# A transformer layer stack on one core: the projection joined with the attention, the softmax division moved into it

## The chip, the core and the metric
The kernel runs on one core of a Trainium2 chip. The metric is device time in microseconds (us), from start to end of the program, as the median of several runs; lower is better. Engines: TensorE (PE, its weight loads PEld), VectorE (DVE), ScalarE (ACT), GpSimd (POOL), and SyncE (SP), which here issues most DMAs.

## What is computed
Two layers over x of shape 2 x 2048 x 256. The change is in the first sublayer of the first layer; what follows (a router with eight experts, a state-space sublayer, a quantized feed-forward) is as before. Cut to what matters:

```
q = (x @ wq.T).reshape(b, s, 4, 4, 16)       # 4 groups of 4 heads, 16 wide
k = (x @ wk.T).reshape(b, s, 4, 16)
v = (x @ wv.T).reshape(b, s, 4, 16)
att = einsum('bsgmd,btgd->bgmst', q, k) / sqrt(16), causal
ctx = einsum('bgmst,btgd->bsgmd', softmax(att), v).reshape(b, s, 256)
x = layernorm(x + ctx @ wo.T)
scores = x @ wr + br ; the best expert's two-layer FFN ; ...
```

## The kernel before
The stages follow one another, each a block of its own with its engines' programs.

*Projection* (`project_phase`, L49). The 4096 tokens are eight segments of 512. TensorE makes q (two blocks of 128 rows), k and v transposed, and v again by rows (`products`, L103). ScalarE and VectorE split q and k into three bf16 parts hi, mid, lo (L130, L152, L135), GpSimd the last (L160); SP stores them to `qk_parts` and `v_rows` in DRAM (`store`, L76).

*Attention* (`attention_phase`, L174). There are eight jobs, one for each batch and group, four heads each. SP loads a job (`load`, L263): 12 DMAs put six pairings of parts on 96 partitions of `qa` and `ka`, one loads `va` (values beside a block of ones, which gives the softmax denominators). There are three sets of these buffers. A job has two halves. In the first, TensorE computes scores row by row only for their maxima (`max_unit`, L315 to L328), 88 units in two PSUM buffers that VectorE reads (L452); `turn` makes the negated maxima into three bf16 rows, which SP carries through DRAM into `qa` (`shift`, L277). In the second, TensorE computes the scores again, transposed and shifted (L345), in 40 steps of four heads, ScalarE takes exps (L399), GpSimd zeroes the causal corners (L426), and TensorE adds up values and denominators (L358). The steps form four quarters of 4, 8, 12 and 16 steps, one for each 512 queries; at a quarter's end ScalarE copies numerators and denominators to `num` (L406) and SP stores them (`store`, L284) undivided.

`schedule` is a list written out before, from costs: it interleaves a job's second half with the next job's 88 maxima. All engines follow it in order. `groups` runs the first job's maxima alone, then the pairs of jobs, six of these in a loop of two rounds with three jobs in each, and at the end the last job's second half alone. SP's program is written out without a loop:

```
load(0, 0)
load(1, 1)
load(2, 2)
def run(jm, je, um, ue):
    if je is not None:
        for q in range(QUADS - 1):
            store(je, q)
    if jm is not None:
        shift(jm, um)
    if je is not None:
        store(je, QUADS - 1)
        if je + NB < NG:
            load(je + NB, ue)
```

The weights and first bias of the experts (8 and 4 MB) and 5 MB of zeroes are moved by ScalarE's queue once the three first jobs are loaded.

*Division and output projection.* `denominators_phase` (L486) gathers all denominators, takes one reciprocal and stores it. `out_project_phase` (L508) loads for each of eight segments the numerators (four groups of 128 rows, of which half are the ones' rows) and the inverses, broadcast by four DMAs; VectorE multiplies (L578), TensorE projects (L644), VectorE adds x and normalizes (L583 to L607), TensorE turns the result (L652) and computes the router's scores (L659).

## Time and profile before

| | us |
|---|---|
| median of 3 runs | 2936.06 (2934.6 to 2937.82) |
| the profiled execution, its own time | 2937.82 |
| span of its profile | 2936.1 |
| TensorE busy | 2240.6 (76%) |
| VectorE busy | 1943.6 (66%) |
| ScalarE busy | 1501.7 (51%) |
| GpSimd busy | 1067.6 (36%) |

The span is the time from the first to the last recorded instruction. A busy share over the whole span mixes stages with different limits, so each stage is read by itself. Of the span the attention takes most up to 1103 us, and what the change leaves alone begins at about 1241 us.

### The profile page before, as it was taken

How to read it: one execution, taken by the hardware profiler on the slowest of the kernel's cores; microseconds unless marked ns; L12 is line 12 of the kernel's file. 1: busy time of each engine (PE TensorE's matmuls, PEld its weight loads, DVE VectorE, ACT ScalarE, POOL GpSimd, SP SyncE). 2: the span in 40 equal slices, each digit the busy share in tenths (PEclk: the TensorE clock that was granted, in tenths of full speed). 3: DMA queues.
4: the chain of work that ended last, by engine and by line, in shares of the span. 5: the costliest groups of instructions: out<-in, count | busy, mean ns of one | idle time of the engine just before them, and what ended most of it. 6: DMA issues, size and time to landing. Idle time of an engine off the chain costs nothing. (4 is left out here: it accounts for less than half of the span.)

```text
span 2936.1 us, 36393 instructions
## 1 busy us (share of the span) xinstructions
PE 2240.6 (76%) x10426; PEld 1005.4 (34%) x10427; DVE 1943.6 (66%) x2208; ACT 1501.7 (51%) x2619; POOL 1067.6 (36%) x939
## 2 busy tenths in 40 slices
PE   7469999899999985709999554567777777786676
PEld 4113333333333224606666321123323333232334
DVE  1578777687787503412222368999989898989981
ACT  3006766666766780102222146586757676766441
POOL 2001101001101100040000146889887878887650
PEclk9559999999999997759999766678888888888888
DMA  6950303303300008660011463434242425152410
GB/s 184 112 244 12 42 6 44 39 8 42 40 10 13 13 8 210 172 228 27 30 32 32 144 209 101 112 74 116 59 122 58 123 58 145 40 145 62 111 43 15
DMA packets 172236, 241.28 MB, mean 82 GB/s; under 512 B 39963, under 2 KB 98811, under 8 KB 171148
## 3 DMA queue, kind: packets, MB, share of 16 engines
q1 hardware_dynamic: 161746, 209.11, 30.1%
q10 hardware_dynamic: 7250, 21.80, 1.9%
q0 software_dynamic: 3072, 8.39, 0.9%
q8 instruction: 74, 1.21, 0.2%
q14 instruction: 94, 0.77, 0.1%
HBM read 171.35 MB, written 67.90 MB: 81 GB/s over the span
## 5 line engine op out<-in xcount | busy, mean ns | idle before, releaser
L452 DVE TENSOR_REDUCE att_mx<-att_mx_ps 128x1 f32<-128x1024 f32 (+5 forms) x704 | 662.1, 978 | 226.5 <-PE att_mx_ps L315 146.5
L399 ACT ACTIVATE att_prob<-att_st_ps 128x512 f32<-128x512 f32 (+3 forms) x1280 | 600.5, 537 | 399.6 <-PE att_st_ps L345 389.5
L1972 POOL TENSOR_TENSOR ssm_h<-ssm_du_s,ssm_b_sb 128x512 f32<-128x512 f32 x512 | 636.2, 1270 | 190.5 <-DVE ssm_hc L1858 134.0
L1802 DVE TENSOR_TENSOR_SCAN ssm_h<-ssm_decay,ssm_carry,ssm_h 128x512 f32<-128x512 f32 x448 | 549.8, 1272 | 54.2 <-POOL ssm_h L1972 39.3
L1673 ACT ACTIVATE ssm_decay<-ssm_delta_s,ssm_a_neg 128x512 f32<-128x512 f32 x512 | 351.0, 688 | 312.1 <-DVE ssm_h L1802 310.8
L328 PE MATMUL att_mx_ps<-att_ka,att_qa 96*128 96x512 bf16 (+3 forms) x1280 | 384.3, 376 | 85.5 <-DVE att_mx L452 49.2
L426 POOL TENSOR_SCALAR_AFFINE_SELECT att_prob<-att_prob 128x512 f32<-128x512 f32 x128 | 81.2, 634 | 940.4 <-ACT att_prob L399 940.4
L345 PE MATMUL att_st_ps<-att_qa,att_ka 99*128 99x512 bf16 (+3 forms) x1280 | 380.3, 353 | 33.3 <-ACT att_prob L399 19.8
L358 PE MATMUL att_acc_ps<-att_prob,att_va 128*32 128x512 f32 (+3 forms) x2560 | 301.3, 542 | 4.9 <-POOL att_prob L426 4.9
L1858 DVE TENSOR_TENSOR ssm_hc<-ssm_h,ssm_c_ps 128x2048 f32<-128x2048 f32 x128 | 290.1, 2266 | 2.4 <-PE ssm_y_ps L1550 1.4
L345 PEld LDWEIGHTS att_st_ps<-att_qa,att_ka 99*128 99x128 bf16 x1280 | 108.6, 97 | 345.6 <-ACT att_prob L399 240.8
L1576 PE MATMUL ssm_f_ps<-ssm_xT,ssmw_w_in 128*128 128x512 f32 x256 | 156.2, 742 | 87.3 <-ACT ssm_sz L1720 47.2
L328 PEld LDWEIGHTS att_mx_ps<-att_ka,att_qa 96*128 96x128 bf16 x1280 | 113.0, 101 | 226.1 <-DVE att_mx L452 133.6
L1550 PE MATMUL ssm_y_ps<-ssm_hc,ssmw_adds 128*32 128x512 f32 x1024 | 168.7, 737 | 14.8 <-DVE ssm_yt L1872 14.8
L1542 PE MATMUL ssm_c_ps<-ssm_bc,ssmw_sel 96*128 96x512 bf16 x128 | 57.8, 452 | 147.7 <-DVE ssm_hc L1858 147.5
L932 DVE TENSOR_TENSOR moe_hb<-moe_h_ps,moe_b 128x1024 f32<-128x1024 f32 x39 | 47.8, 1225 | 168.9 <-PE moe_h_ps L856 168.9
L1655 PE MATMUL ssm_fy_ps<-ffnw_w,ssm_hid 128*128 128x256 f32 x512 | 149.3, 446 | 7.7 <-ACT ssm_hid L1783 7.7
L1646 PE MATMUL ssm_g_ps<-ssm_x3T,ffnw_w 128*128 128x512 f32 x256 | 138.8, 669 | 18.1 <-ACT ssm_hid L1783 13.3
L874 PE MATMUL moe_y_ps<-moe_w,moe_hT 128*128 x624 | 144.4, 384 | 6.2 <-issue 5.6
L856 PE MATMUL moe_h_ps<-moe_w,moe_xT 128*128 x312 | 142.6, 600 | 0.6 <-ACT moe_xT L901 0.6
L1655 PEld LDWEIGHTS ssm_fy_ps<-ffnw_w,ssm_hid 128*128 128x128 f32 x512 | 110.7, 224 | 75.0 <-issue 46.2
L1050 POOL DMA_INDIRECT comb_y<-done_rows,all_pos x8 | 7.8, 970 | 348.1 <-POOLq L35 345.9
(218 smaller groups left out, 2652.6 us busy)
## 6 DMA issues: line engine op xcount, KB each, us to landing
ssm_delta_s<-delta_rows SPq DMA_DIRECT2D x128, 256.0 KB, 4.6
ssm_du_s<-du_rows SPq DMA_DIRECT2D x128, 256.0 KB, 6.7
att_qa<-qk_parts SPq DMA_DIRECT2D x48, 256.0 KB, 10.0
moe_w<-in_ew ACTq DMA_DIRECT2D x1, 8192.0 KB, 23.3
ctx_rows<-att_num SPq DMA_DIRECT2D x32, 256.0 KB, 2.0
wo_num<-ctx_rows SPq DMA_DIRECT2D x8, 1024.0 KB, 7.3
wo_inv<-inv_rows SPq DMA_DIRECT2D x32, 256.0 KB, 9.7
moe_w<-in_ew SPq DMA_DIRECT2D x1, 8192.0 KB, 41.9
```

The lines of the kernel that those rows point to most:

```text
L328: mm = pe.matmul(ps, qa[u][0:KROWS, m, i * P:(i + 1) * P], ka[u][0:KROWS, t0 + c:t0 + c + w], start=True, stop=not diagonal)
L345: pe.matmul(ps, ka[u][0:SROWS, t * P:(t + 1) * P], qa[u][0:SROWS, m, q * SEG + c0:(q + 1) * SEG], start=True, stop=True).then_inc(st_fille ...
L358: mm = pe.matmul(acc_ps[32 * m:32 * m + 32, c0:SEG], va[u][:, t, :], prob[:, (n * GS + m) % PRING, c0:SEG], start=(t == 0), stop=(t == (q ...
L399: act.activation(prob[:, e % PRING, c0:SEG], st_ps[:, e % 3, c0:SEG], ACT.Exp, scale=HD ** -0.5).then_inc(exp_done, 1)
L452: dve.tensor_reduce(mx[:, heads[0]:heads[-1] + 1, i, int(t0 > 0)], src, AX.X, ALU.max).then_inc(mx_read, 1)
L1550: mm = pe.matmul(y_ps[j * NJ:(j + 1) * NJ], adds[:], hc[:, j], start=(g == 0), stop=(g == GROUP_S - 1))
L1576: mm = pe.matmul(f_ps[:], w_in[:, k, col:col + P], xT[:, k], start=(k == 0), stop=(k == KD - 1))
L1655: mm = pe.matmul(fy_ps[:, a // 2, (a % 2) * D:(a % 2 + 1) * D], hid[:, c % 2, a * P:(a + 1) * P], f_w2[:, c], start=False, stop=(c == FK - ...
L1673: act.activation(decay[:, k % DRING], delta_s[:, c % 2, j], ACT.Exp, scale=a_neg[:, k:k + 1]).then_inc(decay_done, 1)
L1802: dve.tensor_tensor_scan(h[:, k % RING], decay[:, k % DRING], h[:, k % RING], 0.0 if first else carry[:, k:k + 1], ALU.mult, ALU.add).then ...
L1858: dve.tensor_tensor(hc[:], h[:, r:r + JS], c_ps[:].unsqueeze(1).broadcast_to([P, JS, SEG]), ALU.mult).then_inc(hc_done, 1)
L1972: pool.tensor_tensor(h[:, k % RING], du_s[:, c % 2, j], b_sb[:, g], ALU.mult).then_inc(drive_done, 1)
```

## The change
The projection has no stage of its own any more. Its first four segments (batch 0) run at the start of the attention's block, in PSUM and SBUF that the attention uses later; the other four are cut into seven pieces each (three of q and k, four of v) and put among the first job's maxima. The constants are loaded after x and the weights. SP issues the loads of jobs 1 and 2 between the stores of the later segments.

After each quarter SP stores the four denominator rows, loads them back as 128 x 16, VectorE takes the reciprocal, SP stores it, loads it broadcast to 16 rows for each head, GpSimd multiplies, and SP stores 16 rows for each of four heads. `ctx_rows` so holds 256 divided rows. `INVERSE_STEP` and `SCALE_STEP` say at which step of the 40 the reciprocal stands on VectorE and the product on GpSimd; the last quarter's stand in the next job. The loads for two jobs on stand behind the first quarter's stores. For the very last quarter the reciprocal is taken of `num` whole and moved within SBUF. The output projection has two halves of 128 rows, and no multiplication. The experts' first bias is loaded between the two stages, by SP; the zeroes come in ten DMAs of half the size. VectorE's and GpSimd's programs are written out without loops.

Cut to its core:

```diff
+INVERSE_STEP = (13, 22, 31, 6)
+SCALE_STEP = (20, 24, 36, 8)
+RUN = SEG * GS // P
 LOADS = 16 * (2 * len(QK_PAIRS) + 1)
...
+        if e % GS == 2 and e // GS in INVERSE_STEP[:QUADS - 1]:
+            schedule.append(("inverse", INVERSE_STEP.index(e // GS)))
     schedule += [("values", NSTEP - 1), ("norm", QUADS - 1)]
+    inverse_at = schedule.index(("scores", INVERSE_STEP[QUADS - 1] * GS))
     schedule.insert(turn_at, ("turn", 0))
-    only_max = [("max", u) for u in range(len(m_units))] + [("turn", 0)]
+    only_max, pieces = [], [("qk", c) for c in range(3)] + [("v", a) for a in range(4)]
+    parts = [(kind, x, n) for n in range(AHEAD, 2 * AHEAD) for kind, x in pieces]
+    for u in range(len(m_units)):
+        only_max.append(("max", u))
+        if u % 3 != 2 and parts:
+            only_max.append(parts.pop(0))
+        for n in range(AHEAD, 2 * AHEAD):
+            if u == ((n - AHEAD) * len(pieces) + 3) * 3 // 2 + 4:
+                only_max.append(("rest", n))
+    only_max.append(("turn", 0))
...
-        num = s.sb("num", [P, 2, SEG])
+        post = s.sb("post", [P, 6, SEG])
+        num, inv, spread = post[:, 0:2], post[:, 2], post[:, 4:6]
+        den_c, inv_c = s.sb("den_c", [P, 2, RUN]), s.sb("inv_c", [P, 2, RUN])
         mx_ps = s.ps("mx_ps", [P, 2, 1024])
...
+                def spread_inverses(j, q):
+                    n = j * QUADS + q
+                    if n == NG * QUADS - 1:
+                        sp.wait_ge(inv_done, n + 1)
+                        for m in range(GS):
+                            sp.dma_start(spread[m * 32:m * 32 + HD, q % 2], inv[m * 32 + HD:(m + 1) * 32]
+                                         ).then_inc(inv_moved[q % 2], 16)
+                        return
+                    sp.wait_ge(num_done, n + 2)
+                    for m in range(GS):
+                        sp.dma_start(den_rows[n, m:m + 1], num[m * 32 + HD:m * 32 + HD + 1, q % 2]).then_inc(den_out, 16)
+                    sp.wait_ge(den_out, 16 * GS * (n + 1))
+                    sp.dma_start(den_c[:, q % 2], den_rows[n].rearrange("m (c n) -> (m c) n", n=RUN)).then_inc(den_in[q % 2], 16)
+                    sp.wait_ge(inv_done, n + 1)
+                    sp.dma_start(inv_rows[n].rearrange("m (c n) -> (m c) n", n=RUN), inv_c[:, q % 2]).then_inc(inv_out, 16)
+                    sp.wait_ge(inv_out, 16 * (n + 1))
+                    for m in range(GS):
+                        sp.dma_start(spread[m * 32:m * 32 + HD, q % 2], inv_rows[n, m].partition_broadcast(HD)
+                                     ).then_inc(inv_moved[q % 2], 16)
                 def store(j, q):
                     b_, g_ = j // GROUPS, j % GROUPS
-                    sp.wait_ge(num_done, j * QUADS + q + 2)
-                    sp.dma_start(ctx_rows[g_, :, bass.ds(b_ * SEQ + q * SEG, SEG)] if isinstance(j, int) else
-                                 ctx_rows[bass.ds(g_, 1), :, bass.ds(b_ * SEQ + q * SEG, SEG)]
-                                 .rearrange("o p n -> (o p) n"), num[:, q % 2]).then_inc(out_stored[q % 2], 16)
+                    at = g_ % 2 * GS * HD
+                    sp.wait_ge(scaled, j * QUADS + q + 1)
+                    for m in range(GS):
+                        sp.dma_start(ctx_rows[g_ // 2, at + m * HD:at + (m + 1) * HD, bass.ds(b_ * SEQ + q * SEG, SEG)],
+                                     num[m * 32:m * 32 + HD, q % 2]).then_inc(out_stored[q % 2], 16)
...
+                sp.dma_start(w_q, wq.rearrange("(k p) n -> p k n", p=P)).then_inc(w_in, 16)
+                load_x(0)
+                sp.dma_start(w_kv, wkv.rearrange("(k p) n -> p k n", p=P)).then_inc(w_in, 16)
+                load_x(1)
+                for t, d in consts:
+                    sp.dma_start(t, d).then_inc(consts_in, 16)
+                for n in range(AHEAD):
+                    load_x(n + 2)
+                    store_parts(n)
+                for u in range(2):
+                    sp.wait_ge(part_stored[u], 64 * (AHEAD // 2))
                 load(0, 0)
+                for n in range(AHEAD, 2 * AHEAD):
+                    store_parts(n)
+                    if n + 2 < 2 * AHEAD:
+                        load_x(n + 2)
+                        load(n - AHEAD + 1, n - AHEAD + 1)
+                for u in range(2):
+                    sp.wait_ge(part_stored[u], 64 * AHEAD)
                 def run(jm, je, um, ue):
+                    if je:
+                        spread_inverses(je - 1, QUADS - 1)
+                        store(je - 1, QUADS - 1)
                     if je is not None:
                         for q in range(QUADS - 1):
+                            spread_inverses(je, q)
                             store(je, q)
+                            if q == 0 and je and je - 1 + NB < NG:
+                                load(je - 1 + NB, (ue - 1) % NB)
                     if jm is not None:
                         shift(jm, um)
-                    if je is not None:
-                        store(je, QUADS - 1)
-                        if je + NB < NG:
-                            load(je + NB, ue)
                 for r in range(NG + 1):
                     run(r if r < NG else None, r - 1 if r else None, r % NB, (r - 1) % NB)
+                spread_inverses(NG - 1, QUADS - 1)
+                store(NG - 1, QUADS - 1)
                 for u in range(2):
...
+                def begin(n):
+                    before = n - 2 if n <= AHEAD else n - 1
+                    if before >= 0:
+                        pe.wait_ge(rest_done, before + 1)
+                        pe.wait_ge(v_copied, before + 1)
+                    pe.wait_ge(x_in[n % 2], n // 2 * 16 + 16)
...
                 pe.sem_inc(pv_done, 2)
+                pe.wait_ge(w_in, 32)
+                for n in range(AHEAD):
+                    for c in range(3):
+                        piece_qk(n, c)
+                    for a in range(4):
+                        piece_v(n, a)
+                pe.wait_ge(filled, 1)
+                pe.wait_ge(consts_in, 16 * len(consts))
+                pe.wait_ge(rest_done, AHEAD)
+                pe.wait_ge(v_copied, AHEAD)
                 groups(pe.Fori, run)
             @block.scalar
                 act.sem_inc(exp_done, 1)
                 act.sem_inc(num_done, 1)
                 for u in range(2):
...
+                def scale(j, q):
+                    pool.wait_ge(inv_moved[q % 2], (j * (QUADS // 2) + q // 2 + 1) * 16 * GS)
+                    pool.tensor_tensor(num[:, q % 2], num[:, q % 2], spread[:, q % 2], ALU.mult).then_inc(scaled, 1)
+                def run(jm, je):
                     if je is not None:
                         for n in range(NSTEP):
+                            if n in SCALE_STEP[:QUADS - 1]:
+                                scale(je, SCALE_STEP.index(n))
+                            elif n == SCALE_STEP[QUADS - 1] and je:
+                                scale(je - 1, QUADS - 1)
                             if steps[n][1] >= steps[n][0] * SB_PER_QUAD:
...
+                def residue(n):
+                    dve.wait_ge(hi_done, n + 1)
+                    if n >= 2:
+                        dve.wait_ge(lo_done, n - 1)
+                    dve.tensor_tensor(rest[:, n % 2], qk_ps(n), hi[:, n % 2], ALU.subtract).then_inc(rest_done, 1)
...
+                def inverse(j, q):
+                    if j * QUADS + q == NG * QUADS - 1:
+                        dve.wait_ge(num_done, NG * QUADS + 1)
+                        dve.reciprocal(inv[:], num[:, q % 2]).then_inc(inv_done, 1)
+                        return
+                    dve.wait_ge(den_in[q % 2], (j * (QUADS // 2) + q // 2 + 1) * 16)
+                    dve.reciprocal(inv_c[:, q % 2], den_c[:, q % 2]).then_inc(inv_done, 1)
+                def run(jm, je):
+                    for at, (kind, n, *x) in enumerate(order(jm, je)):
+                        if je and at == inverse_at:
+                            inverse(je - 1, QUADS - 1)
                         if kind == "max":
                             max_unit(jm, n)
                         elif kind == "turn":
                             shift(jm)
+                        elif kind == "rest":
+                            residue(n)
+                        elif kind == "inverse":
+                            inverse(je, n)
...
                 def load_ctx(n, u):
-                    sp.dma_start(num[u][:], ctx_rows[:, :, bass.ds(n * SEG, SEG)].rearrange("g p n -> p g n")
+                    sp.dma_start(cn[u][:], ctx_rows.rearrange("g p n -> p g n")[:, :, bass.ds(n * SEG, SEG)]
                                  ).then_inc(seg_in[u], 16)
-                    for m in range(GS):
-                        sp.dma_start(inv[u][32 * m:32 * m + 32],
-                                     inv_rows.rearrange("(g m) n -> m g n", m=GS)[m:m + 1, :, bass.ds(n * SEG, SEG)]
-                                     .broadcast_to([32, GROUPS, SEG])).then_inc(seg_in[u], 16)
...
-ZEROINGS = SORTED * D // (P * 2048)
+ZERO_W = 1024
+ZEROINGS = SORTED * D // (P * ZERO_W)
-        project_phase(nc, xT, wq, wkv, qk_parts, v_rows)
-            later = [(e_w1[:], ew1.rearrange("e (k p) n -> p (e k) n", p=P), weights_in),
-                     (e_b1[:], eb1.partition_broadcast(P), weights_in)]
+            later = [(e_w1[:], ew1.rearrange("e (k p) n -> p (e k) n", p=P), weights_in)]
-            denominators_phase(nc, ctx_rows, inv_rows)
+            e_b1 = sb("b1", [P, E, F])
+                    sp.dma_start(e_b1[:], eb1.partition_broadcast(P)).then_inc(weights_in, 16)
```

In instructions, first SP's queue in a job that has loads (the second job's exps). What stood there before, from the shift's load on (the x3 are the job's first three quarters):

```order
L281 DMA att_qa<-shift_rows 3x8192
L287 DMA ctx_rows<-att_num 128x512
L267 DMA att_qa<-qk_parts 16x4x2048
L270 DMA att_ka<-qk_parts 16x2048
...
L273 DMA att_va<-v_rows 128x16x16
L287 DMA ctx_rows<-att_num 128x512 x3
L279 DMA shift_rows<-att_sh 64x3x128
```

Now (`att_post` holds `num` and the broadcast inverses), from the last quarter of the job before to the second quarter's inverse:

```order
L213 DMA att_qa<-shift_rows 3x8192 [waits att_sh_out]
L226 DMA den_rows<-att_post 1x512 [waits att_num_done]
L226 DMA den_rows<-att_post 1x512 x3
L228 DMA att_den_c<-den_rows 128x16 [waits att_den_out]
...
L241 DMA ctx_rows<-att_post 16x512 [waits att_scaled]
L241 DMA ctx_rows<-att_post 16x512 x3
L199 DMA att_qa<-qk_parts 16x4x2048
...
L205 DMA att_va<-v_rows 128x16x16
L226 DMA den_rows<-att_post 1x512 [waits att_num_done]
L226 DMA den_rows<-att_post 1x512 x3
L228 DMA att_den_c<-den_rows 128x16 [waits att_den_out]
```

The 13 loads stood at the start of the job's exps, behind the previous job's last store; they now stand behind two full chains and ahead of the second quarter's rows.

VectorE in the same job had 88 reads in a row, then the turn. Now:

```order
L513 TENSOR_REDUCE att_mx<-att_mx_ps 128x2 [waits att_mx_filled] x8
L513 TENSOR_REDUCE att_mx<-att_mx_ps 128x1 [waits att_mx_filled] x8
L540 RECIPROCAL att_inv_c<-att_den_c 128x16 [waits att_den_in1]
L513 TENSOR_REDUCE att_mx<-att_mx_ps 128x1 [waits att_mx_filled] x18
L540 RECIPROCAL att_inv_c<-att_den_c 128x16 [waits att_den_in0]
L513 TENSOR_REDUCE att_mx<-att_mx_ps 128x1 [waits att_mx_filled] x26
L540 RECIPROCAL att_inv_c<-att_den_c 128x16 [waits att_den_in1]
L513 TENSOR_REDUCE att_mx<-att_mx_ps 128x1 [waits att_mx_filled] x20
L540 RECIPROCAL att_inv_c<-att_den_c 128x16 [waits att_den_in0]
L513 TENSOR_REDUCE att_mx<-att_mx_ps 128x1 [waits att_mx_filled] x8
```

The reciprocals (of the previous job's last quarter, then the job's first, second and third) stand after 16, 34, 60 and 80 maxima, each with a wait for its gathered denominators. The next reads wait behind it.

## Rows read from the trace of the kernel before

**Rows 1.** Timeline of the projection's start: start us, us, engine, line, op, names, count, idle before.
```profile
11.88 0.46 SPq L74 DMA_DIRECT2D proj_xin<-in_xT  x1
...
16.70 5.47 PE L108 MATMUL proj_qk<-proj_xin,proj_wq 128*128 128x512 f32 x8 [16.70 <-DMA proj_xin<-in_xT]
...
23.93 1.45 ACT L130 ACTIVATE proj_hi<-proj_qk 128x1536 bf16<-128x1536 f32 x1 [11.71 <-PE proj_qk L108]
...
30.86 1.45 ACT L130 ACTIVATE proj_hi<-proj_qk 128x1536 bf16<-128x1536 f32 x1 [2.18 <-PE proj_qk L108]
```

**Rows 2.** Timeline from the projection's last store to the first maximum.
```profile
80.84 0.49 SPq L83 DMA_DIRECT2D v_rows<-proj_vout  x1
...
87.21 0.37 SPq L267 DMA_DIRECT2D att_qa<-qk_parts  x1
...
108.62 0.27 PE L328 MATMUL att_mx_ps<-att_ka,att_qa 96*128 96x128 bf16 x1 [34.44 <-DMA att_va<-v_rows]
```

**Rows 3.** Windows of the first job's maxima (42, then 46 units): PE, PEld, DVE, ACT, POOL busy, clock, DMA share, GB/s.
```profile
109.00:155.10 46.10, 34.66 (x117) 11.65 (x116) 35.82 (x42) 0.00 (x0) 0.00 (x0) 0.50 1.06 156
...
sum 100.60, PE 74.81 PEld 21.19 DVE 82.75 ACT 0.00 POOL 0.00; mean PE 37.40 PEld 10.60 DVE 41.38 ACT 0.00 POOL 0.00
```

**Rows 4.** Windows, the granted clock after the seam and inside a job.
```profile
557.00:558.00 1.00, 0.41 (x2) 0.00 (x0) 0.00 (x0) 0.60 (x1) 0.00 (x0) 0.50 1.15 139
567.00:568.00 1.00, 0.82 (x8) 0.33 (x5) 1.00 (x2) 0.66 (x2) 0.00 (x0) 1.00 1.20 147
260.00:270.00 10.00, 8.84 (x55) 2.80 (x52) 7.96 (x10) 6.39 (x12) 0.00 (x0) 1.00 0.01 2
```

**Rows 5.** One whole job (window), and VectorE's reads in it (timeline).
```profile
331.10:442.40 111.30, 105.70 (x707) 37.34 (x705) 84.09 (x93) 77.01 (x165) 10.15 (x16) 1.00 0.23 31
...
365.24 1.56 DVE L452 TENSOR_REDUCE att_mx<-att_mx_ps 128x1 f32<-128x1024 f32 x2 [0.50 <-PE att_mx_ps L328]
...
396.88 1.23 DVE L452 TENSOR_REDUCE att_mx<-att_mx_ps 128x1 f32<-128x1024 f32 x1 [0.82 <-PE att_mx_ps L328]
```

**Rows 6.** Prices of DMAs (KB each, us to landing) and of a GpSimd product.
```profile
331.60 0.44 SPq L267 DMA_DIRECT2D att_qa<-qk_parts  x1
...
337.20 0.43 SPq L273 DMA_DIRECT2D att_va<-v_rows  x1
...
att_va<-v_rows SPq DMA_DIRECT2D x1, 128.0 KB, 15.5
...
shift_rows<-att_sh SPq DMA_DIRECT2D x8, 48.0 KB, 2.0
...
den_den<-ctx_rows SPq DMA_DIRECT2D x1, 256.0 KB, 3.4
...
L1972 POOL TENSOR_TENSOR ssm_h<-ssm_du_s,ssm_b_sb 128x512 f32<-128x512 f32 x512 | 636.2, 1270 | 190.5 <-DVE ssm_hc L1858 134.0
```

**Rows 7.** Timeline at the seam: the shifts' stores of two jobs, and TensorE between.
```profile
546.47 0.59 SPq L279 DMA_DIRECT2D shift_rows<-att_sh  x1
...
556.70 0.61 PE L345 MATMUL att_st_ps<-att_qa,att_ka 99*128 99x512 bf16 x1 [3.53 <-issue]
...
667.99 0.59 SPq L279 DMA_DIRECT2D shift_rows<-att_sh  x1
```

**Rows 8.** Timeline of SP between attention and output projection.
```profile
1103.12 0.33 SPq L287 DMA_DIRECT2D ctx_rows<-att_num  x1
...
1116.17 0.39 SPq L557 DMA_DIRECT2D wo_w_o<-in_wo  x1
```

**Rows 9.** Output projection: first product, last score, one segment's window; landing of the experts' first bias.
```profile
1130.99 1.62 PE L644 MATMUL wo_y_ps<-wo_w_o,wo_cn 128*128 128x256 f32 x3 [28.56 <-DVE wo_cn L578]
...
1216.60:1222.70 6.10, 6.04 (x16) 4.95 (x17) 5.42 (x21) 0.20 (x1) 0.00 (x0) 0.57 0.00 0
...
1241.02 0.19 DVE L612 TENSOR_TENSOR all_scores<-wo_r_ps,all_br 128x32 f32<-128x32 f32 x1 [6.66 <-PE wo_r_ps L659]
...
moe_b<-in_eb ACTq DMA_DIRECT2D x1, 4096.0 KB, 32.5
```

312 lines of the change are left out of this document (124 added, 188 removed).

## The prediction
> **What bounds the kernel now.** I read the timeline's start first, then the one stage in which only row maxima are taken, one job in the middle, the seam at the loop's back edge, and the output projection.
>
> In the projection TensorE never waits once started: the high parts of two consecutive segments are copied 6.93 us apart [rows 1], so eight segments are 55.4 us. Between its last product and the first maximum TensorE idles 34.4 us [rows 2]: last store, a change of stage, and the first job's loads, 21.4 us from their first issue (87.21) to the first matmul (108.62).
>
> From 109 to 209.6 us the first job's maxima run alone [rows 3]: 88 reads by VectorE, the clock at half all the time, VectorE busy 82.8 of 100.6 us, TensorE 74.8: ping-pong, not one full engine. A job after that (exps of one group, maxima of the next) is TensorE's: 105.7 of 111.3 us at full clock, VectorE 84.1 [rows 5]. At the seam after the third job the maxima's last result leaves 121.5 us after its predecessor instead of 111.3 [rows 5, 7]: 10.2 us lost. The output projection starts behind VectorE's multiplication by the inverses and takes 110 us from first product to last score [rows 9]. All after 1241 us is untouched.
>
> **The change, part by part.** Sums are against the profiled execution (span 2936.1, its time 2937.8); the median of the runs is 1.8 lower.
>
> *Start: -42.* Constants no longer go first. From the first issue of the projection's loads to the first matmul it was 16.70 - 11.88 = 4.8 us after that of x [rows 1]; x is now issued at about 1.3, so TensorE starts at 6.1. From its first matmul to the last store's issue it was 80.84 - 16.70 = 64.1 us for eight segments; four fewer take 27.7 off: 42.5. That store lands some 2.8 later, without a change of stage; then 21.4 us of loads [rows 2]: maxima start at 66.7 instead of 108.6. The other four segments go into the maxima. Bounds -38 and -44 (a landing more or less).
>
> *Maxima joined with four projections: +8.* The first 42 maxima took 46.1 us and carried 34.7 us of TensorE at half clock, 17 at full [rows 3]. Now 28 pieces stand among them: 27.7 us of TensorE at full clock, and four subtractions of 1.8 us on VectorE. A q or k piece is about 1.7 us (three of them and four short v pieces make the 6.93; the first two took 5.47 us, starting up [rows 1]) and so longer than a read of 1.2 us; each should hold the next maximum up by half a microsecond, twelve of them 6, less 2 for faster units, and the subtractions add 7: the 42 take 57 us, +11. For that the clock must rise. After the seam TensorE was continuously busy again from 562 on, and the clock, half before, was full by 567; in a job it stays full through stretches in which TensorE is 88% busy (260 to 270) [rows 4]. The pieces keep it busy from the first maximum on, so I take full clock. If it stays for the last 46 maxima, half of a large unit's matmul comes off each pair, some 23 x 0.35 = 8 us; there TensorE is idle near half the time, so I take 4 of these. One more us is waiting for x behind the second job's loads. Bounds: -5 (pieces hidden whole), +35 (half clock stays: 55.4 + 34.7 against 46.1, less what overlaps).
>
> *Jobs: +15.* Each quarter's chain is now four rows out, one gather in, a reciprocal on VectorE, one store, four broadcasts, a product on GpSimd, four stores: 14 DMAs for one, all on SP. The added computing hides: the reciprocals take 16 columns, and GpSimd does 1.3 us [rows 6] beside 10.2 us of selects in 111 [rows 5]. What counts is that the reciprocals stand at fixed places in VectorE's order (after 16, 34, 60 and 80 maxima), so late data stops the maxima and, two buffers on, TensorE. With a store landing in 2.0, a gather in that to 3.4, and 0.47 per further issue (331.60 to 337.20 for 13) [rows 6], "rows out and gathered" is 6.5 us, "inverse to broadcast" about 6, product and stores 2.8. In a job begun at 331.1, VectorE ends the 34th maximum at 366.8 and the 60th at 396.06 [rows 5]: 35.7 and 65.0 us in (the second is 396.88 less 0.82 of idling). The last quarter of the job before is done by 25, the first quarter's denominators are gathered by 31.5: in time. Its inverse at 35.7 gives stores at 43 to 44.4, and behind them the next loads at 44.8. These take 21.1 us: first issue 331.60, last landing 337.20 + 15.5 [rows 6], so 66. The second quarter's rows stand behind them in the same queue; gathered at 67.5 to 69.5. VectorE would have begun its next read at 65.8 (396.88); with two PSUM buffers TensorE's next unit but one waits for that read, so I count no slack. So 1.9 to 3.9, say 3.0 us, in each of the five jobs with loads. The third quarter is gathered at 83.5, wanted at 90.3. Bounds: 0 (the small stores find their way early) and +45 (chain 6 us longer).
> No row tells on how many of the 16 engines a store of one row goes. The Trainium skill (DMA: Bandwidth & Descriptors, Queues, rings and completion order) has each engine consume a queue's descriptors in ring order; a one-row store would by that wait for one ring alone, and if that ring is free 2 us sooner, the sum would be 10 lower. The same page (Rules for kernel authors) asks for small transfers to be coalesced, under 64 KB being mostly overhead, which speaks against all 14 of 2 to 32 KB; no price of it goes into the sum, as the waits are counted one by one above.
>
> *The seam: -6.* Of the 10.2 us, 3.5 are the wait behind the branch [rows 7]; the rest came with the loads in flight and half clock. The loads now run 45 to 66 us into a job. The branch's 3.5 stays. Bounds 0 and -10.
>
> *End of attention: -1.* Before, 13.05 us from the last quarter's store to the next stage's first load (1103.12 to 1116.17) [rows 8]. Now a reciprocal of 512 columns (3.4), four moves (3.7), product 1.3, four stores 3.4. Bounds -3 and +4.
>
> *Output projection: -41.* Products over 128 real rows in 2 halves instead of 4: a segment costs TensorE about 6.5 us at full clock, VectorE's chain 6.1, without the 2.3 us product (1216.6 to 1222.7) [rows 9]. It moves 1.5 MB, not 3. So some 6.7 us a segment, against 110 / 8 = 13.8 with the ends. First, though, the expert bias (4 MB) goes ahead in the same queue: behind 8 MB it landed after 32.5 us, a third of that is 10.8. Start 1115.2, bias 10.8, its own loads 5: TensorE starts at 1131, as before (1130.99). Then 7.2 for a first half-clocked segment, 8 x 6.7, and 4.2 for the last turn and routing: 1196; with 3 us for dips of the clock 1199 against 1241 and, less the 1 us of the part before, -41. Bounds -28 and -47. The bias no longer fills the queue in the maxima stage; nothing waited for it there.
>
> Sum: -42 + 8 + 15 - 6 - 1 - 41 = -67: 2871 for a run like the profiled one, **2869** for the median.
>
> **Rivals.**
> *The loads do not delay the second quarter* (chance 0.20): for it, the one-row stores use few packets; against, one queue. 2869 - 15 = 2854.
> *The stall costs the clock as well* (0.20): at the seam 3.5 us without matmuls took the clock to half, and it was full again by 567 [rows 4]. The stall here is nearly as long. Another 4 us a job, x5: 2889.
> *Half clock in the joined maxima* (0.15): for it, TensorE 75% busy there never got full clock [rows 3]; against, the pieces. 2869 + 27 = 2896.
> *Slower than before* (0.05): small transfers land late always, not in 2.0 to 3.4 us. At 6 us a landing both halves of the chain are 13.4 us: GpSimd holds the selects by 5 us, the first quarter's inverse comes 3 to 4 us late, the second's 14, in all 23 us a job: 5 x 20 more, and 9 in each of two others, 2987. At 4.5 us the same walk gives 12 us a job, 9 more in five: 2914; so it decides from about 5 us on. For it, landings of 10 to 15 us beside loads; against, 2.0 for the shifts' store [rows 6].
>
> **Numbers.** Forecast 0.38, the four rivals 0.60, the change hardly acting at all 0.02. A measurement of this kernel tells 0.2%, 6 us, from no change. Faster 0.93, same 0.02, slower 0.05. The range: down, the stall gone and 15 of the start's, joined stage's and output's bounds; up, half clock in the maxima and some of the stall's bound: 2838 to 2912.
>
> **What would show it.** First maximum near 67 us; clock full soon after; the first job's exps from about 184 (218 before); in jobs 1 to 5 VectorE waiting 2 to 4 us for the gathered denominators before its second reciprocal in the job's order by quarter, in none of the others; jobs 1 to 5 at 114 us, 6 at 111; no second wait at the seam; about 68 us from the output projection's first product to its last score. Wrong: waits of VectorE at every reciprocal, GpSimd's selects late, or the output projection's first product more than 17 us after the stage before it ends.

## The result, and the profile after

The changed kernel takes **2864.5 us** (median of 4 runs, 2863.1 to 2867.1), the kernel before 2936.9 in the same rounds (4 runs, 2934.6 to 2941.1): a ratio of 0.975, 95% interval 0.974 to 0.977, 72 us less. I forecast 2869. The profiled execution has a span of 2862.7 us, against 2936.1.

The two timelines side by side, in us from the span's start; the column of differences shows where the 73 us arise. The "first maximum" is VectorE's first read of scores:

| place | before | after | gained so far |
|---|---|---|---|
| first maximum | 109.2 | 67.5 | 41.7 |
| 43rd maximum starts | 155.2 | 136.8 | 18.4 |
| last maximum of job 0 ends | 209.6 | 191.3 | 18.3 |
| first exponential of job 0 | 218.0 | 199.5 | 18.5 |
| first exponential of job 7 | 1010.3 | 990.4 | 19.9 |
| output projection's first load | 1116.2 | 1097.0 | 19.2 |
| its first product | 1131.0 | 1111.2 | 19.8 |
| its last score | 1241.0 | 1175.1 | 65.9 |
| last product of the experts' first layer | 1638.0 | 1568.0 | 70.0 |
| end of the span | 2936.1 | 2862.7 | 73.4 |

The start, answering to [rows 1, 2]. Timeline of the changed kernel: start us, us, engine, line, op, names, count, idle before.
```profile
1.29 0.46 SPq L247 DMA_DIRECT2D att_post<-in_xT  x1
...
5.75 4.64 PE L383 MATMUL att_st_ps<-att_post,att_prob 128*128 128x512 f32 x5 [5.75 <-DMA att_prob<-in_wkv]
...
46.12 0.34 SPq L199 DMA_DIRECT2D att_qa<-qk_parts  x1
...
66.89 0.27 PE L317 MATMUL att_mx_ps<-att_ka,att_qa 96*128 96x128 bf16 x1 [30.23 <-DMA att_va<-v_rows]
```
The x load at 1.29 us, TensorE at 5.75, job 0's loads from 46.12, the first matmul of the maxima 20.8 us later: each within 0.8 us of its place in the sum.

The joined maxima, answering to [rows 3]. Windows (PE, PEld, DVE, ACT, POOL busy, clock, DMA share, GB/s), first 42 maxima, last 46:
```profile
67.00:136.80 69.80, 51.02 (x230) 27.21 (x228) 41.69 (x46) 12.09 (x12) 9.27 (x3) 0.86 0.81 119
136.80:191.30 54.50, 40.09 (x106) 9.65 (x106) 46.98 (x47) 1.18 (x1) 3.09 (x1) 0.51 0.76 292
```
The clock is at 0.86 with the pieces among the maxima, where it was 0.50. But 69.3 us are not the 57 that I forecast, and one wait tells most of it. Timeline of SyncE's issues, and TensorE's row at the wait:
```profile
94.98 0.42 SPq L205 DMA_DIRECT2D att_va<-v_rows  x1
95.45 14.79 SPq L254 DMA_DIRECT2D qk_parts<-att_hi  x1
...
112.66 1.12 SPq L247 DMA_DIRECT2D att_post<-in_xT  x1
```
```profile
120.88 2.05 PE L383 MATMUL att_st_ps<-att_post,att_prob 128*128 128x512 f32 x2 [9.69 <-DMA att_post<-in_xT]
```
The store behind the thirteen loads of job 1 takes 14.79 us in the "us" column: the issue itself lasts that long, where the one before it took 0.42. I read this as a full queue, which holds SyncE until some of the loads are done; the trace shows the duration alone. The x of segment 7 stands behind it, is issued at 112.66, and TensorE idles 9.69 us.

The kernel before had the same thing in its trace, where nothing waited for it. The first load of its job 2, behind the thirteen of job 1:
```profile
110.85 13.41 SPq L267 DMA_DIRECT2D att_qa<-qk_parts  x1
```

A job and the seam, answering to [rows 5, 7]. Windows of jobs 1, 2 and 3; VectorE at the second quarter's reciprocal of job 1; TensorE at the seam:
```profile
312.30:425.20 112.90, 105.89 (x707) 37.36 (x705) 84.60 (x98) 77.26 (x166) 15.24 (x20) 1.00 0.25 31
425.20:540.30 115.10, 105.79 (x703) 37.25 (x702) 84.58 (x97) 77.11 (x165) 15.24 (x20) 0.99 0.24 31
540.30:653.80 113.50, 107.77 (x711) 38.70 (x709) 84.69 (x97) 77.51 (x165) 15.23 (x20) 0.98 0.24 31
```
```profile
379.73 0.25 DVE L540 RECIPROCAL att_inv_c<-att_den_c 128x16 f32<-128x16 f32 x1 [2.44 <-DMA att_den_c<-den_rows]
```
```profile
539.69 0.61 PE L334 MATMUL att_st_ps<-att_qa,att_ka 99*128 99x512 bf16 x1 [3.47 <-issue]
```
The added VectorE and GpSimd work shows (GpSimd 15.2 us a job, 10.2 before) and TensorE's 105.8 is what it was [rows 5]. VectorE waits 2.44, 1.27, 1.23, 2.64 and 1.24 us for the gathered denominators ahead of the second quarter's reciprocal in jobs 1 to 5, and at no other in jobs 0 to 6. What SyncE issues just before the wait of job 1, the last of the thirteen loads first:
```profile
362.83 0.42 SPq L205 DMA_DIRECT2D att_va<-v_rows  x1
363.30 11.67 SPq L226 DMA_DIRECT2D den_rows<-att_post  x4
378.06 0.34 SPq L228 DMA_DIRECT2D att_den_c<-den_rows  x1
```
The first of the four stores, of one row of 2 KB, takes 10.79 of the 11.67 us to issue. The gather, which waits until all four have landed, is issued 0.6 us after the last load has (362.83 + 14.65 = 377.48).

The prices of the small transfers, answering to [rows 6] (KB each, us to landing):
```profile
ctx_rows<-att_post SPq DMA_DIRECT2D x128, 32.0 KB, 1.7
moe_b<-in_eb SPq DMA_DIRECT2D x1, 4096.0 KB, 12.6
...
att_post<-inv_rows SPq DMA_DIRECT2D x124, 32.0 KB, 1.8
...
att_den_c<-den_rows SPq DMA_DIRECT2D x31, 8.0 KB, 1.6
...
inv_rows<-att_inv_c SPq DMA_DIRECT2D x31, 8.0 KB, 1.4
```
The output projection, answering to [rows 8, 9]. Timeline, then windows inside it:
```profile
1096.97 0.40 SPq L611 DMA_DIRECT2D wo_w_o<-in_wo  x1
...
1111.18 1.19 PE L688 MATMUL wo_y_ps<-wo_w_o,wo_cn 128*128 128x256 f32 x2 [28.82 <-DMA wo_cn<-ctx_rows]
...
1175.13 0.19 DVE L662 TENSOR_TENSOR all_scores<-wo_r_ps,all_br 128x32 f32<-128x32 f32 x1 [6.66 <-PE wo_r_ps L703]
```
```profile
1121.00:1141.00 20.00, 17.94 (x116) 16.61 (x117) 17.37 (x64) 4.97 (x7) 0.00 (x0) 1.00 0.75 236
1141.00:1161.00 20.00, 19.48 (x117) 17.89 (x117) 15.57 (x59) 6.25 (x8) 0.00 (x0) 0.91 0.60 190
```
64 us from first product to last score, 110 before. TensorE is busy 97% of the second window and 90% of the first, VectorE 78% and 87%: TensorE is the bound there now.

### The profile page after: what moved, and what is told of

It reads as the page before. It is cut to its first block and busy times, and to the rows that moved or that the text cites. A ratio compares the mean times of both kernels' runs of the same rounds, so it can differ in the third digit from the quotient of the medians.

```text
span 2862.7 us, 35563 instructions
## 1 busy us (share of the span) xinstructions
PE 2202.1 (77%) x10298; PEld 977.4 (34%) x10299; DVE 1932.3 (67%) x2231; ACT 1500.8 (52%) x2619; POOL 1108.7 (39%) x971
## 5 line engine op out<-in xcount | busy, mean ns | idle before, releaser
L317 PE MATMUL att_mx_ps<-att_ka,att_qa 96*128 96x512 bf16 (+3 forms) x1280 | 371.5, 365 | 80.2 <-DVE att_mx L513 48.6
L470 POOL TENSOR_TENSOR att_post<-att_post 128x512 f32<-128x512 f32 x32 | 40.6, 1269 | 348.5 <-DMA att_post<-inv_rows 340.0
```

Source lines behind the costliest of these rows:

```text
L317: mm = pe.matmul(ps, qa[u][0:KROWS, m, i * P:(i + 1) * P], ka[u][0:KROWS, t0 + c:t0 + c + w], start=True, stop=not diagonal)
```

## The experiments

Each kernel is timed in five rounds beside the kernel before (medians 2936 to 2939 us); its ratio is to be held against the changed kernel's 0.9753.

| kernel | ratio to before, 95% | median us |
|---|---|---|
| changed_again | 0.9755 (0.9741 to 0.9770) | 2863.3 |
| x_ahead | 0.9752 (0.9734 to 0.9769) | 2865.3 |
| unjoined | 0.9765 (0.9752 to 0.9778) | 2869.3 |
| load_third | 0.9972 (0.9960 to 0.9984) | 2931.7 |
| load_start | 0.9934 (0.9918 to 0.9950) | 2920.7 |
| inverse_24 | 0.9727 (0.9707 to 0.9747) | 2860.3 |
| bias_behind | 0.9767 (0.9744 to 0.9790) | 2867.5 |
| bias_last | 0.9810 (0.9796 to 0.9824) | 2882.0 |
| later_sync | 0.9721 (0.9706 to 0.9737) | 2857.4 |
| best | 0.9691 (0.9673 to 0.9710) | 2844.5 |
| spread | 0.9719 (0.9699 to 0.9739) | 2851.1 |
| four_groups | 0.9846 (0.9829 to 0.9863) | 2891.2 |

**How far two executions differ.** The changed kernel again, unedited:

> The changed kernel itself once more, on the chip and in the rounds of the run beside it, as a measure of what two executions of one program differ by: theory A, a median within 4 us of 2864.5 and stages ahead of the output projection within 2 us of the first profile, what follows the experts' last product within 6 us; theory B, a difference of over 8 us, which would put the verdicts on the single moves (4 to 8 us) in doubt.

Theory A: first maximum 67.5, last 191.5, last score 1175.2, within 0.7 us of the first profile at each row of the first table but the last (2860.1 for 2862.7); the x wait is 10.62 us, VectorE's five waits 0.95 to 2.16. From the load of x1 (the stage behind the output projection) to the end it took 1683.9 us, and 1686.6 the first time. The intervals reach 4 to 7 us to either side, so the moves below are judged by their stages, not by medians alone.

**The joined maxima.** First the x load:
```diff
                     if n + 2 < 2 * AHEAD:
                         load_x(n + 2)
-                        load(n - AHEAD + 1, n - AHEAD + 1)
+                load(1, 1)
+                load(2, 2)
```


> The changed kernel with one move in SyncE's program: the loads of jobs 1 and 2 are issued after the parts and x of all eight segments, not between them. In the changed kernel TensorE waits 9.7 us at 111 us for the x of segment 7, whose load is issued 17 us late because the queue is full of job 1's load. Theory A (the wait and the clock that it loses are the missed part of the joined maxima): the wait falls under 1.5 us, the granted clock stays above 0.9 to unit 42, unit 42 starts 10 to 17 us earlier (136.8 to 120-127), and the kernel is 10 to 17 us faster than the changed one (about 2850). Theory B (TensorE would have waited anyhow, for the vector engines' maxima or the parts' copies, and the clock falls in any case): unit 42 within 3 us of 136.8, time within 3 us of 2864.5. Theory C (jobs 1 and 2 need their loads early): the first maxima gain but job 0 starts with a wait of TensorE on job 1's tiles, and under half of A's gain is left.

TensorE's wait for x is gone and the 42 maxima take 60.0 us (65.8 to 125.8): theory A, to that point. The clock was 0.90 on the mean. Windows of x_ahead:
```profile
67.00:126.00 59.00, 49.94 (x226) 26.73 (x225) 41.51 (x46) 12.35 (x12) 9.28 (x3) 0.90 0.29 92
126.00:180.40 54.40, 40.23 (x106) 9.59 (x106) 46.86 (x47) 0.92 (x1) 3.09 (x1) 0.50 0.98 152
```
But the first exponential came at 196.7, only 2.8 us ahead of the changed kernel's: the gain was given back, though not as theory C had it. Timeline of SyncE: job 0's shift goes out as one small store and comes back as one small load.
```profile
182.37 0.71 SPq L211 DMA_DIRECT2D shift_rows<-att_sh  x1
189.56 0.26 SPq L213 DMA_DIRECT2D att_qa<-shift_rows  x1
```
```profile
196.09 0.60 PE L335 MATMUL att_st_ps<-att_qa,att_ka 99*128 99x512 bf16 x1 [15.01 <-DMA att_qa<-shift_rows]
```
In the changed kernel these two stand at 193.44 and 195.61, 2.2 us apart; here 7.2, and TensorE then waits for the second until 196.1. The DMA engines were at 0.98 all through the second window: the experts' weights and the ten zeroing stores, which ScalarE issues once all loads have landed, now lay across the shift. So ScalarE's issues (the last two lines of its start) were taken out, the weights put behind job 0's shift in SyncE's program, and the stores behind job 0's first chain:
```diff
-                for dst, src, done in later:
-                    act.dma_start(dst, src).then_inc(done, 16)
...
                     if jm is not None:
                         shift(jm, um)
+                    if je is None:
+                        sp.wait_ge(filled, 1)
+                        dst, src, done = later[0]
+                        sp.dma_start(dst, src).then_inc(done, 16)
...
                             store(je, q)
+                            if q == 0 and not je:
+                                for dst, src, done in later[1:]:
+                                    sp.dma_start(dst, src).then_inc(done, 16)
```


> The kernel x_ahead (loads of jobs 1 and 2 behind the x of all segments) with one more move: the experts' first weights and the ten zeroing stores are no longer issued by ScalarE during job 0's maxima, but by SyncE, the weights behind job 0's shift and the stores behind the first quarter's chain of job 0. Theory A (in x_ahead the 11 us gained in the maxima were lost again since the shift's two small transfers lay behind those 13 MB: 7.2 us for the first, 6.5 for the second, against 2.2 and about 4 in the changed kernel): the step from the last maximum (180) to the first exponential falls from 16.5 to 8.5 us, first exponential at 188 to 190, and the kernel is 9 to 12 us faster than the changed one (about 2854). Theory B: the large transfers now lie in the way of the chains of job 0, VectorE waits there, and 5 us or more of it are lost again in job 0. Theory C: something else holds the first scores back (loads of jobs 1 and 2): the step stays above 12 us.

The step from last maximum to first exponential fell to 9.2 us (182.4 to 191.6), as A has it, 8 us ahead of the changed kernel. Job 1 was 4.0 us longer (116.8), with a wait of 3.32 at its second reciprocal, and the median gain is 7 us, not 9 to 12. bias_behind, which moves nothing in the attention, has the same wait of 3.32 in job 1 and takes 115.3 us for it, so most of that may not be the move's doing. In best (below), which has the same move and a later reciprocal, job 1 takes 111.2 us, so there the large transfers cost it nothing.

What joining is worth by itself:
```diff
-AHEAD = SEQ // SEG
+AHEAD = TOK // SEG
```
(with the loads and waits that follow from it.)

> The changed kernel with all eight segments projected ahead of the first maximum, and the maxima of job 0 by themselves as in the kernel before; all else as changed. Theory A (the two terms of the start as measured: of the 41.7 us that the first maximum came earlier some 32 us are the four segments moved behind it, and 23 us of them come back inside the maxima): first maximum at 97 to 101, the 88 maxima in 98 to 102 us, first exponential at 206 to 211, so 7 to 11 us slower than the changed kernel (about 2873). Theory B (as I forecast it, 8 us back and not 23): 24 us slower than the changed kernel. Theory C (joining is worth nothing or costs; the gain at the start is that of the constants' block alone): within 3 us of the changed kernel, or faster.

First maximum 95.5, the maxima 100.4 us, first exponential 203.9, median 4.8 us above the changed kernel: A's split, 2 us below its ranges. Of the 41.7 us at the start 28.0 belong to the four segments moved, and joining them with the maxima keeps 4.4 us of these (199.5 against 203.9). The other 14 I put down to the constants and the stage change that went: of these the x load alone starts 10.6 us earlier (1.29 for 11.88). In best (below), where TensorE does not wait for x, joining keeps 10.3 us of the 28 (193.6 against 203.9).

And the pieces spread over 70 maxima, on top of best:
```diff
-        if u % 3 != 2 and parts:
+        if u % 5 in (0, 2) and parts:
```
(The subtractions' places follow from it, and the loads of jobs 1 and 2 stand between the x loads again.)

> The kernel best with the 28 pieces of the projection spread over 70 of the 88 maxima (2 pieces in 5 maxima) and not over the first 42 (2 in 3); the loads of jobs 1 and 2 stand between the x loads again, as in the changed kernel, since the segments now come every 18 maxima. In x_ahead the granted clock was 0.90 in the joined part and 0.50 in the 46 maxima behind it, where TensorE was busy 40 of 54 us. Theory A (the projection's products keep the clock up wherever they lie): clock 0.9 or more in the whole stretch, the maxima are bound by VectorE, and the 88 take 98 to 106 us where best takes about 114, so the kernel is 8 to 16 us faster than best. Theory B (with fewer products per maximum the clock falls to half in the whole stretch): 65 us of work at full clock are 130 at half, the maxima take 120 to 132 us, 6 to 18 us slower than best. Theory C (between: the total stays as it is): within 3 us of best.

C in the profile: 116.2 us for the 88 maxima, 116.8 in best. Over the stretch the clock was 0.71, neither A's nor B's, and in slices of 10 us it went between 0.50 and 1.00. The median is 6.5 us above best's, with intervals that overlap (0.9699 to 0.9739, 0.9673 to 0.9710), and the profile can't show a difference: the profiled execution was the fastest of spread's five, 2841.1 us, and best's 2842.3. So C holds for the stage, and for the median it stays open.
```profile
67.00:182.00 115.00, 93.79 (x335) 41.97 (x336) 86.94 (x91) 12.82 (x12) 12.36 (x4) 0.71 0.53 92
```
(The window of spread that holds its maxima.)

**The next job's loads.** Two kernels put them elsewhere:
```diff
-                            if q == 0 and je and je - 1 + NB < NG:
+                            if q == QUADS - 2 and je and je - 1 + NB < NG:
```


> The changed kernel with the next job's loads issued behind the third quarter's chain instead of the first's. Theory A (the loads in the queue are what makes VectorE wait 1.2 to 2.6 us ahead of the second quarter's reciprocal in jobs 1 to 5): those waits fall under 0.5 us, 8.8 us of VectorE's idle time in all; TensorE, which sets these jobs' length and lost about 1.4 us each to them in two of the jobs only, gains 2 to 4 us, the kernel is at 2860 to 2863. Theory B (the waits come from elsewhere): they stay. Theory C (the loads now land too late or in the way of the shift's transfers at the seam): the seam's wait grows by 2 us or more a job and the kernel is 5 to 15 us slower.

The waits of the second reciprocal were gone, as A says, and C's mechanism came, at 12 us a job where it had 2 or more: jobs 1 to 5 took 124.7 to 126.1 us, and the kernel 67 us more than the changed one. The loads now stood straight ahead of the shift. Timeline of SyncE in load_third:
```profile
419.47 0.42 SPq L205 DMA_DIRECT2D att_va<-v_rows  x1
419.94 12.46 SPq L211 DMA_DIRECT2D shift_rows<-att_sh  x1
434.45 0.25 SPq L213 DMA_DIRECT2D att_qa<-shift_rows  x1
```
From the store's issue to the load's it is 14.5 us, where the store lands in 2.0 when nothing is ahead of it.

load_start issues them at the job's start:
```diff
                         store(je - 1, QUADS - 1)
+                        if je - 1 + NB < NG:
+                            load(je - 1 + NB, (ue - 1) % NB)
...
-                            if q == 0 and je and je - 1 + NB < NG:
-                                load(je - 1 + NB, (ue - 1) % NB)
```


> The changed kernel with the next job's loads issued at the job's start, behind the last quarter's stores of the job before (where they stood before the change), and not behind the first quarter's chain. Behind the third quarter's chain they cost 12.5 us a job, since the shift's two transfers then waited 14.5 to 16 us. Theory A (a transfer that follows the loads in SyncE's queue waits some 14 us to be issued, so the first quarter's chain is late): VectorE waits 3 to 10 us ahead of the first quarter's reciprocal in jobs 1 to 5, and the kernel is 5 to 40 us slower than the changed one. Theory B (there is room: the first quarter's reciprocal is asked for 14 us after the loads): waits of 0 to 2 us, the ones of the second quarter gone, time within 3 us of the changed kernel or up to 4 less.

Theory A, beyond its range of 5 to 40 us: VectorE waits 9.5 to 11.2 us ahead of the first quarter's reciprocal, jobs 1 to 5 take 122.1 to 127.5 us, and the kernel is 56 us slower than the changed one. Timeline of VectorE in job 1 of load_start:
```profile
357.65 0.25 DVE L540 RECIPROCAL att_inv_c<-att_den_c 128x16 f32<-128x16 f32 x1 [9.49 <-DMA att_den_c<-den_rows]
```
So of the three places tried only the changed kernel's, behind the first quarter's chain, has room for them, and it is worth 56 to 67 us, nearly the change's whole gain. Behind the second quarter's chain they were not tried.

Then the reciprocal instead of the loads:
```diff
-INVERSE_STEP = (13, 22, 31, 6)
-SCALE_STEP = (20, 24, 36, 8)
+INVERSE_STEP = (13, 24, 31, 6)
+SCALE_STEP = (20, 26, 36, 8)
```


> The changed kernel with the second quarter's reciprocal two steps later (24 instead of 22) and its multiplication at step 26 instead of 24, loads left where they are. Theory A (VectorE asks too early): the waits of 1.2 to 2.6 us ahead of the second quarter's reciprocal are gone, no new one ahead of the third's, time 1 to 4 us less than the changed kernel. Theory B (VectorE's idle time is free since TensorE sets the jobs' length): the waits go but the time stays within 1 us. Theory C: the third quarter's chain, now later in SyncE's queue, makes its reciprocal wait in all eight jobs: 5 us or more slower.

No wait is left ahead of a reciprocal in jobs 0 to 6, and the sum of their lengths (from first exponential to first exponential) is 786.1 us, 790.9 in the changed kernel: 4.7 less, and 4.3 in the medians, just over A's range. Jobs 1 and 4, with waits of 2.44 and 2.64, gained 1.6 and 1.8; jobs 2, 3 and 5, with 1.2 to 1.3, gained 0.4, 0.9 and 0.4. In four of the five jobs the gain is some 0.9 us less than the wait was, so about 1 us of such a wait cost TensorE nothing.

**The output projection.** The halves undone:
```diff
-                        sp.dma_start(ctx_rows[g_ // 2, at + m * HD:at + (m + 1) * HD, bass.ds(
+                        sp.dma_start(ctx_rows[g_, m * 32:(m + 1) * 32, bass.ds(
...
-                        for g in range(HALVES):
+                        for g in range(GROUPS):
```


> The changed kernel with the output projection over four groups of 128 rows (64 of them padding, whose weights are zero), as before the change, instead of two halves; the division stays in the attention. It parts the output projection's gain (124.9 us from its first load to the last score before, 78.1 after, 46.7 in all) into the halves and the rest. Theory A (TensorE sets a segment's length, it is busy 56.6 of 64 us there; 16 more products a segment at 0.27 us each): 3.5 to 4.3 us a segment, 28 to 34 us in all, about 2895. Theory B (VectorE's chain of 6.1 us a segment sets it, and the gain came from the multiplication and the broadcast loads that went): 0 to 8 us, about 2868. Theory C (half and half): 12 to 22 us.

A's mechanism, its size below the range: from first load to last score 102.7 us (1099.1 to 1201.8) where the changed kernel takes 78.2. The first six scores come every 9.4 to 9.5 us (in the changed kernel every 6.6 on the mean), and in the middle TensorE is never idle. Window of four_groups:
```profile
1129.00:1149.00 20.00, 20.00 (x111) 18.00 (x109) 12.82 (x46) 3.74 (x5) 0.00 (x0) 1.00 0.79 250
```
So 24.5 of the 46.7 us are the halves. The other 22 are what is left: VectorE's multiplication and the broadcast loads of the inverses, which no run parts. The DMA engines were full in that stage before the change (share 1.01 below), and are not in four_groups (0.79 above), which speaks for the loads. Window of the kernel before:
```profile
1171.00:1191.00 20.00, 17.50 (x104) 15.60 (x102) 11.43 (x31) 2.88 (x4) 0.00 (x0) 1.00 1.01 252
```

The bias, instead of ahead of the stage, was then tried in three other places. Behind the first loads, in the same queue:
```diff
                 for u in range(2):
                     load_ctx(u, u)
                     load_x(u, u)
+                dst, src, done = bias_load
+                sp.dma_start(dst, src).then_inc(done, 16)
```


> The changed kernel with the experts' first bias (4 MB broadcast) issued behind the output projection's first loads and not ahead of them. In the changed kernel the first product of the output projection starts 14.2 us after its first load is issued. Theory A (those loads share the DMA engines with the bias, which is ahead of them): the first product starts 6 to 10 us after its first load, the time to the last score falls by 5 to 8 us, and the kernel by as much (about 2858). Theory B (the wait is for the ctx tiles' own transfer of 13 us, whatever else runs): within 1 us of the changed kernel. Theory C (the bias then lies across the loads of segments 2 and 3): the start gains and the third segment loses the same.

Theory C: the first product came 5.8 us behind the first load and not 14.2, and the last score at 1175.4, where it had been: the ctx tiles of segments 2 and 3 landed after 10.3 and 7.6 us. Then behind the second weights, after the stage:
```diff
                     sp.dma_start(x1[:], x1_rows.rearrange("(t p) d -> p t d", p=P)).then_inc(x1_in, 16)
                     sp.dma_start(e_w2[:], ew2.rearrange("e (k p) n -> p (e k) n", p=P)).then_inc(weights_in, 16)
+                    sp.dma_start(e_b1[:], eb1.partition_broadcast(P)).then_inc(weights_in, 16)
```


> The changed kernel with the experts' first bias loaded behind the second weights, after the output projection, and not ahead of it. With it just behind the first loads the first product came 9 us earlier and the last score not at all, since the ctx tiles of segments 2 and 3 then took 10.3 and 7.6 us to land and not 4. Theory A (the bias costs the output projection its transfer time wherever it lies in it): first product 5 to 6 us after its first load, ctx tiles in 3.5 to 6 us, and the time from first load to last score falls from 78.1 to 69-71 us, the kernel by 7 to 9 us (about 2857). Theory B (the projection's own cadence sets the end whatever its start): the last score moves by under 3 us. Theory C (the bias now delays the experts' second weights or the scatter): what is gained comes back ahead of the first expert product.

Again C: 72.1 us from first load to last score (78.2), so the bias costs 6, and the first expert product 98.2 us behind the x1 load and not 74.4. Timeline of SyncE in bias_last:
```profile
1167.69 0.39 SPq L2140 DMA_DIRECT2D all_x<-x_rows  x1
1168.12 8.00 SPq L2141 DMA_DIRECT2D moe_w<-in_ew  x1
1176.17 24.00 SPq L2142 DMA_DIRECT2D moe_b<-in_eb  x1
```
```profile
1200.62 0.42 DVE L780 TENSOR_REDUCE route_best<-all_scores 128x32 f32<-128x256 f32 x1 [33.76 <-PEq L2137]
```
The routing behind this stage starts once SyncE has issued all of it, and the last issue took 24 us. In the changed kernel the same wait is there and smaller: the issue of the 8 MB takes 8.41 us, to 1185.0, and the routing starts at 1185.4, 10 us after the last score. No run moved that one.

**The moves together**, the bias now from ScalarE's queue ahead of the last two segments:
```diff
+                with act.Fori(0, NSEG // 2 - 1) as i:
+                    for u in range(2):
+                        turned(i * 2 + u, u)
+                dst, src, done = bias_load
+                act.dma_start(dst, src).then_inc(done, 16)
+                for u in range(2):
+                    turned(NSEG - 2 + u, u)
```


> Three moves together on the changed kernel: those of later_sync (loads of jobs 1 and 2 behind all x, the large transfers issued by SyncE behind job 0's shift and first chain), that of inverse_24 (second quarter's reciprocal two steps later), and the experts' bias issued by ScalarE's queue ahead of the output projection's last two segments: behind the second weights it brought the last score 9 us forward but its issue took 24 us on SyncE ahead of the scatter. Theory A (three separate causes, gains add up): first exponential at 188 to 192, no wait of VectorE ahead of reciprocals in jobs 1 to 5, 69 to 71 us from the output projection's first load to the last score, the first expert product 74 us behind the x1 load: 18 to 23 us faster than the changed kernel (2842 to 2847). Theory B (the bias on another queue takes transfer time from the last segments' stores and the x1 load): that third is lost, about 2852. Theory C (job 0's chains wait behind the large transfers once the reciprocals are moved): about 2850.

(turned is ScalarE's work of one segment.) **2844.5 us**, ratio 0.969 against 0.975: 20 us below the changed kernel and 93 below the one before, theory A. First exponential at 193.6, 1.6 late; no wait of VectorE at a reciprocal in jobs 0 to 6, and 786.4 us for these jobs; 71.4 us from first load to last score; 73.8 from the x1 load to the first expert product. Landing of the ctx tiles and the bias in best:
```profile
wo_cn<-ctx_rows SPq DMA_DIRECT2D x8, 512.0 KB, 4.5
...
moe_b<-in_eb ACTq DMA_DIRECT2D x1, 4096.0 KB, 15.4
```
```profile
1140.25 0.40 ACTq L739 DMA_DIRECT2D moe_b<-in_eb  x1
```
The same 4 MB take 0.40 us to issue in ScalarE's queue, where nothing is ahead of them, and took 24.00 behind the 8 MB. The Trainium skill (DMA: Bandwidth & Descriptors, Rules for kernel authors) says that spreading DMAs over issuing engines gives no bandwidth and saves sequencer issue time only; the trace agrees with both: the bias took 15.4 us to land against 12.6, and the last segments' stores beside it landed after 11.2 and 6.5 us, not 2.9.

## Why the prediction came out right

The total is 4.5 us off in the medians, and that is in part luck: the joined maxima came out 15 us dearer than forecast, while the jobs with their seams (10), the output projection (6) and what lies behind it (7.5) came out cheaper. Against the profiled executions:

| term | forecast | measured |
|---|---|---|
| start | -42 | -41.7 |
| maxima joined | +8 | +23.4 |
| jobs and seams | +9 (15 - 6) | -1.4 |
| end of attention | -1 | +0.7 |
| output projection | -41 | -46.7 |
| behind it | 0 | -7.5 |

(The measured column is the table's stages; the step from last maximum to first exponential, -0.2, is not in it.)

*Start.* Right in its steps, and unjoined splits it into 28 for the segments and 14 for the rest.

*Maxima.* Two sizes failed. "One more us is waiting for x behind the second job's loads" was 9.7: I priced the transfers it shares, not an issue that lasts 14.79 us behind the loads. The trace of the kernel before had that price (13.41), and I did not use it. Without the wait the 42 maxima take 60.0 us against my 57. And the last 46 gain nothing (54.4 us, as before): I took 4 for a full clock, and the granted clock there was 0.51, that is, half. That TensorE's clock rises with the pieces was right. The first exponential so came at 199.5, where I had about 184.

*Jobs.* The waits are where I put them, in jobs 1 to 5 ahead of the second quarter's reciprocal and nowhere else, at 1.2 to 2.6 us against 1.9 to 3.9. Two steps failed. The small transfers land in 1.4 to 1.8 us, where I took 2.0 to 3.4 from larger ones; the gathers so land 66.2 to 68.0 us into the job, not 67.5 to 69.5. And "I count no slack" was wrong: 8.8 us of waits in all cost 3 of job length (1.5 and 1.4 in jobs 1 and 4), and taking them away gained 4.7 in inverse_24. The seams gave 4.2 (jobs 2 and 3 together 232.8 before, 228.6 after) for my 6, and the branch's 3.5 stayed. With both, jobs 1 to 5 took 111.6 to 115.2 us for my 114. The rule that each engine takes a queue's descriptors in ring order (the Trainium skill, DMA: Bandwidth & Descriptors, Queues, rings and completion order) could by my estimate have shortened these waits by 2 us each, had the one ring of a one-row store been free sooner. In the trace such a store is indeed a single packet of 2 KB. But it does not land sooner: in jobs 1 to 5 the gather, which waits for all four rows, is issued between 0.3 us before and 0.6 us after the last load's landing. The rule of the Trainium skill (same page, Rules for kernel authors) to coalesce below 64 KB did not decide anything here: 14 transfers of 2 to 32 KB a chain, and up to job 6 no wait of VectorE from them but behind the loads.

*Output projection.* The bias delays the first product by 8.8 us (14.2 from the first load, 5.4 in bias_last) for my 10.8, so that the stage starts as before, as forecast. A score every 6.6 us is the forecast 6.7. What was too much is the 3 us for dips of the clock, which those 6.6 hold already, and about a microsecond at the ends: 64 us from first product to last score, not 68.

*Behind it.* I had nothing there, and 7.5 us came. From the x1 load to the end, eleven of the experiments' profiles, with nothing edited there, took 1680.5 to 1689.9 us (bias_last, which moved a load there, 1704.9), the changed kernel 1686.6 and the kernel before, in its one profile, 1694.1. Executions of like code differ by more than the 7.5, but the kernel before lies 4 us above the highest of them; whether these 4 us have a cause was not tried and stays open.

*Rivals.* That the loads don't delay the second quarter was nearly true in its effect on time (3 us for the 15), not in its mechanism: the wait for the gather was there in all five jobs. The stall did not cost the clock (1.00 over job 1, with its wait of 2.44). The joined maxima were not at half clock. The slower case, late small transfers, did not come, yet load_third and load_start show its mechanism at another place: the same chain behind the loads costs 56 to 67 us.

## What to carry to other kernels

A load's place in a queue has two prices: when it lands itself, and how long the next issue stands behind it; ask for each short chain in the same queue who waits for it, and how soon. A stall that is removed ahead of a stage moves everything behind it into other company: look what large transfer the next small one now meets. Work moved from ahead of a stage into it is worth only the difference of the two, here 4 us of 28, and 10 once no transfer held it up. A long issue in the old trace is a price to note even where nothing waits for it there.

## What the runs showed of the hardware

- The issue behind thirteen loads of one job (first issue to last 5 to 6 us, the last lands 13 to 17 us after its issue) takes 9.8 to 15.3 us over all runs when it follows at once: 9.8 to 11.8 for a row of 2 KB in the jobs, 11.9 to 13.1 for the 48 KB of a shift (load_third), 11.1 to 13.4 for a load of the next job, 12.9 to 15.3 for the parts of a segment. A broadcast of 4 MB behind 8 MB of weights takes 24.00 us to issue.
- A store of one row of 2 KB is one packet; in jobs 1 to 5 of the changed kernel the four issued behind the loads have all landed within 0.6 us of the loads' last landing.
- Transfers of 8 to 32 KB in an otherwise quiet queue land in 1.4 to 1.8 us; beside large transfers of another engine's queue a 48 KB store took 7.2 instead of 2.2 (x_ahead).
- Where maxima alone run, the granted clock was half (0.50 and 0.51), with TensorE busy 40 of 54 us; with pieces of projection among them, two in three maxima, 0.86 to 0.90, and two in five 0.71. Around the x wait it was half again (window of the changed kernel):
```profile
112.00:124.00 12.00, 3.12 (x4) 1.33 (x5) 1.04 (x2) 1.23 (x1) 3.09 (x1) 0.50 1.06 195
```
